# Vector order, last tile chosen alone, weights moved behind the first products, PSUM sums added last

## The chip, the cores and the metric

One core of a Trainium2 chip runs the kernel. The metric is the device time of one execution in microseconds (us). The engines are TensorE (PE), VectorE (DVE), ScalarE (ACT), GpSimd (POOL) and SyncE (SP, here only a DMA queue); each runs its own instruction stream in order and they meet at semaphores.

## The reference

Input `x` is 2 x 512 x 128 (float32), the context 2 x 32 x 96. Two layers, each attention and then a feed-forward part, with residual sums:

```python
x = x + L0_xattn(layernorm(x), ctx)        # one head, 32 keys
x = x + L0_ffn(layernorm(x), gates ...)    # a recurrence of two steps over the batches
x = x + L1_xattn(layernorm(x), ctx, ...)   # 16 heads of 64, 32 keys each
x = x + L1_ffn(layernorm(x), w_gate, W1, b1, W2, b2)
# L1_ffn: gate = softmax(x @ w_gate.T) over 8 experts, the best 2 of each token;
#         out = sum over the two of score * (gelu(x @ W1[e] + b1[e]) @ W2[e] + b2[e])
```

## The kernel before

All order is written out by hand, one function per engine, with semaphores; no planner decides anything. Tokens are cut into 8 tiles of 128 (`t` = 0 to 7; batch `b` has 4). The change touches four stages.

**Attention of layer 1.** Per tile: `scores1(t)` (PE, 128 x 512 scores), `max1`, `shift1` (DVE, subtract the row maxima of the 16 heads), `exp1` (ACT), `sum1`, `reciprocal1` (DVE), the weighting of the probabilities (POOL, line 351), `turn1` (PE, four transposes), the copy of the turned probabilities out of PSUM (ACT, line 403), `attend1` (PE, four products and one for the gate logits), `add1` (DVE, residual and logits). `shifted1` has three buffers, `probs1` and `probs1T` have two. On PE the loop over `t` issues `scores1(t + 4)`, then `attend1(t - 1)`, then `turn1(t)` for t below 6; for t = 6 and 7 the turn comes first. Before tile 0's weighting, POOL's stream has `power(2, 0)` and `power(2, 1)` (lines 329 and 330): the reciprocal deviations of batch 0 and batch 1, each of which waits for `take_moments` of that batch on DVE.

**Choice of experts and places.** `pick(b)` (DVE) compares the 8 logits of each token pairwise and marks the first and the second. PE counts (`totals`, `ranks`), DVE turns ranks into places (`take_rank`, `lay_tiles`, `mark_tiles`), and one-hot matrices `row_hot` are made from `minus_row` on three engines: POOL makes four of batch 0 (after `row_ready` 1, with `power(3, 1)` after the first two) and two of batch 1, ACT four and two, DVE four (`mark_rows`). Their products with `tile_hot` give the list of tokens in each slot, `dest` and `fetch`.

**Slots.** 23 slots of 128 tokens go through one expert each. POOL issues an indirect DMA per slot that gathers the tokens (line 379), and from its thirteenth gather on also one per slot that scatters results to DRAM (line 388), for slots 0 to 18; slots 19 to 22 are summed by PE into two PSUM banks (`give_back`). Per slot DVE normalises (`normalize_slots`), copies the transposed tile (`take_xgT`), stages W1 (`stage_w1`) and scales the result (`take_y`). In slot 0 and 1 the weights of the tokens also pass through: `split_weights`, `mark_parts` (DVE), `turn_both`, `shares`, `second_biases` (PE), `read_weights` (DVE).

**End.** SP and ACT load the scattered results back (`back`, lines 304 and 553; the trace calls the buffer `late`) after the last scatter has landed. DVE adds the two PSUM sums to `x`, then four loaded pieces, and SP stores each batch when its last sum is done.

Of the kernel before, what the change touches and what calls it, by code (L numbers as in the profile page):

```python
# [7 lines left out]
I32 = mybir.dt.int32  # L8
# [52 lines left out]
def two_layers(nc, i, out):  # L61

    ctx = ExitStack()
    with ctx:
# [3 lines left out]
        def sem(name):  # L68
            return ctx.enter_context(nc.semaphore(name))
# [103 lines left out]
        starts = sb("starts", [P, E + 1])  # L173
        begin = sb("begin", [P, B * TOP * T, E])
        begin_at = sb("begin_at", [P, B, TOP, T])
        tile_at = sb("tile_at", [P, B, TOP, T])
        row_hot = sb("row_hot", [P, B, TOP, T, P], F16)
# [80 lines left out]
        gexp_arg, gexp_ready, off_row_ready = sem("gexp_arg"), sem("gexp_ready"), sem("off_row_ready")  # L258
        first_added, row_by_act, normal_ready = sem("first_added"), sem("row_by_act"), sem("normal_ready")
        zeroed, token_in, token_ready, part_ready = sem("zeroed"), sem("token_in"), sem("token_ready"), sem("part_ready")  # L260
# [134 lines left out]
        def _(act):  # L395
# [142 lines left out]
            for n in range(SLOTS):  # L538
                if n == 1:
# [18 lines left out]
        def _(pe):  # L558
# [168 lines left out]
            def attend1(t):  # L727
                pe.wait_ge(p1T_ready, t + 1)
# [4 lines left out]
                o = bank(ATTEND_BANKS[t])  # L733
                for k in range(KC):
                    mm(o[:, 0:WIDE], probs1T[:, t % 2, k, :], val1[:, t // T, k, :], start=(k == 0), stop=False)
                mm(o[:, 0:E], xT[:, t // T, P * (t % T):P * (t % T) + P], wgT[:, :], start=False).then_inc(o1_step, 1)


# [145 lines left out]
            for j in range(SLOTS + 1):  # L884
                if j < SLOTS:
                    product1(j)
                if j == 0:
                    turn_both()
                    shares()
                if j == 1:  # L890
                    second_biases()
                if j + 2 < SLOTS:
                    turn_slots(j + 2)
                if j >= 1:
                    product2(j - 1)
                if j - 2 >= BY_DMA:
                    give_back(j - 2)
# [4 lines left out]
        def _(dve):  # L902
# [195 lines left out]

            def pick(b):

                every = [P, T, E, E]
                dve.wait_ge(added1, T * (b + 1))
                s = logit[:, b]
                done(v.tensor_tensor(lead[:, b], s.unsqueeze(2).to_broadcast(every), s.unsqueeze(3).to_broadcast(every),
                                     ALU.subtract))
                done(v.tensor_tensor(ahead_of[:, b], lead[:, b], outrank.unsqueeze(1).to_broadcast(every), ALU.is_ge))
                done(v.tensor_reduce(standing[:, b], ahead_of[:, b], X, ALU.add))
                v.tensor_scalar(chosen[:, b], standing[:, b], TOP - 0.5, None, ALU.is_lt).then_inc(chosen_ready, 1)
                for k in range(TOP):
                    last = v.tensor_scalar(picked[:, b, k], standing[:, b], float(k), None, ALU.is_equal)  # L1110
                return last

            def take_rank(b):

                r = bank((4, 5)[b])[:, 0:T * E].rearrange("p (t e) -> p t e", e=E)
                dve.wait_ge(rank_psum, b + 1)
                done(v.tensor_tensor(place[:, b], picked[:, b], r.unsqueeze(1).to_broadcast([P, TOP, T, E]), ALU.mult))
                with nc.allow_low_precision(reason="whole numbers under 2**24"):
                    done(v.tensor_reduce(rank[:, b], place[:, b], X, ALU.add))
                done(v.tensor_scalar(whole[:, b], rank[:, b], -P, None, ALU.bitwise_and))  # L1120
                return v.tensor_tensor(minus_row[:, b], whole[:, b], rank[:, b], ALU.subtract)

# [15 lines left out]
            def mark_tiles():  # L1138

                done(v.tensor_tensor(begin[:, :, :], picked[:, :].rearrange("p b k t e -> p (b k t) e"),  # L1140
                                     starts[:, 0:E].unsqueeze(1).to_broadcast([P, B * TOP * T, E]), ALU.mult))
                done(v.tensor_reduce(begin_at[:, :].rearrange("p b k t -> p (b k t)"), begin[:, :, :], X, ALU.add))
                done(v.tensor_tensor(tile_at[:, :], begin_at[:, :], whole[:, :], ALU.add))
                v.tensor_tensor(tile_hot[:, :].rearrange("p b k t n -> p (b k t) n"),
# [85 lines left out]
            mark_rows()  # L1230
# [58 lines left out]
            for b in range(B):  # L1289
                dve.wait_ge(summed, b + 1)  # L1290
                v.tensor_tensor(x[:, b], by_tile(bank(SUM_BANKS[b])), x[:, b], ALU.add).then_inc(first_added, 1)
            for b in range(B):
                for k in range(TOP):
                    dve.wait_ge(back_in[TOP * b + k], 16)
                    if k == 0:
                        dve.wait_ge(first_added, b + 1)
                    else:
                        dve.wait_ge(half_added, b + 1)
                    v.tensor_tensor((x, xn)[k][:, b], by_tile(back[:, k, b]), x[:, b], ALU.add).then_inc(  # L1299
                        (half_added, res_ready)[k], 1)  # L1300

# [92 lines left out]
```

## Time and profile before

| | |
|---|---|
| median of three runs | 145.74 us (145.55 to 146.44) |
| profiled execution | 144.92 us, of which the span in the trace is 143.1 us |
| busy, share of the span | PE 125.3 us (88%), DVE 94.6 (66%), POOL 70.7 (49%), ACT 62.4 (44%) |
| granted TensorE clock, mean | 0.984 |

A row of the timeline has the start in us from the span's start, the duration, the engine, the line of the kernel, the operation, output and inputs by name and shape, the count, and in brackets the idle time of that engine just before it with what released it. A row with x8 merges eight instructions. Idle time of an engine that nothing waits for costs nothing.

### The profile page before, as it was taken

What the parts mean: (1) busy time and instruction counts of PE and PEld (TensorE: products, weight loads), DVE (VectorE), ACT (ScalarE), POOL (GpSimd) and SP (SyncE); (2) the same over time, 40 slices, a digit from 0 to 9 for tenths busy, and PEclk for the clock granted to TensorE, in tenths of its full rate; (3) what the DMA queues carried; (4) which work ended last, traced back from release to release, by engine and by line L of the source; (5) the groups of instructions that cost most, each with busy time, mean ns of one, the idle gap of its engine ahead of it and who ended that gap; (6) DMA issues with size and microseconds to landing.
All of it is one profiled execution on the core that took longest, in us unless ns stands there. A gap on an engine that the chain in (4) does not pass through costs nothing.

```text
span 143.1 us, 3052 instructions
## 1 busy us (share of the span) xinstructions
PE 125.3 (88%) x900; PEld 100.7 (70%) x900; DVE 94.6 (66%) x308; ACT 62.4 (44%) x175; POOL 70.7 (49%) x83
## 2 busy tenths in 40 slices
PE   6998999999999998898771389999999999999930
PEld 2663897645777585786330376999999999999920
DVE  6697775625469999987777832666677776620082
ACT  1202244724627645468924033655556655543000
POOL 0142126000032775494967777877787877771000
PEclk9999999999999999999999779999999999999998
DMA  5999989991030000002202122111122222112603
GB/s 88 369 295 357 235 321 431 364 323 46 0 121 30 0 0 0 2 5 74 76 1 55 42 55 60 56 49 47 48 46 38 55 37 50 54 42 83 230 0 149
DMA packets 7680, 15.51 MB, mean 108 GB/s; under 512 B 1134, under 2 KB 4590, under 8 KB 7408
## 3 DMA queue, kind: packets, MB, share of 16 engines
q1 hardware_dynamic: 5312, 10.99, 22.5%
q0 software_dynamic: 1344, 2.58, 7.9%
q10 hardware_dynamic: 1008, 1.73, 3.8%
q8 instruction: 8, 0.13, 0.4%
q14 instruction: 8, 0.07, 0.1%
HBM read 12.15 MB, written 3.35 MB: 108 GB/s over the span
## 4 chain that ended last, share of the span: by engine, by line
PE 62%; DVE 19%; POOL 8%; issue 6%; DVEq 1%; ACT 0%; POOLq 0%
PE psum L560 58%; PE psum L563 5%; POOL row_hot L363 4%; POOL probs L351 2%; DVE small L1035 2%; DVEq L1238 1%; DVE stats L914 1%; DVE shifted L1042 1%; DVE rows L1299 1%; DVE small L1047 1%; DVE small L1051 1%; DVE v_band L951 1%; POOL rows L358 1%; POOL rows L330 1%; DVE xg L1246 1%
## 5 line engine op out<-in xcount | busy, mean ns | idle before, releaser
L547 ACT ACTIVATE hT<-psum,setup 128x128 f32<-128x128 f32 x92 | 26.2, 368 | 28.1 <-PE psum L560 28.1
L379 POOL DMA_INDIRECT xg<-table,fetch x23 | 22.8, 991 | 7.9 <-issue 5.8
L560 PE MATMUL psum<-xgT,w_now 128*128 128x128 f32 x184 | 25.4, 282 | 0.5 <-DVE xgT L1253 0.5
L560 PE MATMUL psum<-w,hT 128*128 x184 | 24.3, 275 | 0.0
L560 PEld LDWEIGHTS psum<-xgT,w_now 128*128 128x128 f32 x184 | 23.2, 198 | 0.9 <-DVE xgT L1253 0.9
L388 POOL DMA_INDIRECT returned<-y_out,dest x19 | 19.9, 1048 | 5.8 <-issue 4.6
L560 PEld LDWEIGHTS psum<-w,hT 128*128 128x128 f32 x184 | 22.4, 192 | 0.0
L1259 DVE TENSOR_SCALAR y_out<-psum,row_weight 128x128 f32<-128x128 f32 x23 | 8.1, 350 | 18.4 <-PE psum L560 18.2
L329 POOL TENSOR_SCALAR var_eps<-rows 128x4 f32<-128x4 f32 x7 | 1.8, 256 | 32.0 <-DVE rows L917 32.0
L560 PE MATMUL psum<-zeros 128*128 128x512 f16 x54 | 15.2, 424 | 1.2 <-DVE zeros L934 1.2
L1241 DVE COPY w_now<-w 128x512 f32 x23 | 10.0, 434 | 2.9 <-issue 2.3
L563 PE MATMUL psum<-setup,xg 128*128 128x128 f32 x23 | 6.6, 287 | 5.4 <-DVE xg L1246 5.4
L351 POOL TENSOR_TENSOR probs<-shifted,small 128x512 f32<-128x512 f32 x8 | 8.4, 1051 | 5.3 <-DVE small L1051 3.8
L560 PEld LDWEIGHTS psum<-val,probs1T 128*128 128x128 f32 x64 | 7.9, 190 | 4.0 <-ACT probs1T L403 4.0
L560 PE MATMUL psum<-val,probs1T 128*128 128x136 f32 x64 | 9.4, 290 | 1.4 <-ACT probs1T L403 1.4
L560 PE MATMUL psum<-key,xT 128*128 128x32 f32 (+1 forms) x32 | 10.0, 441 | 0.5 <-DVE bias L955 0.4
L560 PEld LDWEIGHTS psum<-zeros 128*128 128x128 f16 x54 | 5.5, 110 | 6.9 <-issue 2.2
L563 PEld LDWEIGHTS psum<-setup,xg 128*128 128x128 f32 x23 | 3.3, 144 | 6.8 <-DVE xg L1246 6.0
L1246 DVE TENSOR_SCALAR xg<-xg 128x128 f32<-128x128 f32 x23 | 8.1, 355 | 0.0
L403 ACT ACTIVATE probs1T<-psum 128x512 f32<-128x512 f32 x8 | 4.8, 597 | 7.6 <-PE psum L563 7.6
L560 PE MATMUL psum<-y_out,late 128*128 128x128 f32 x64 | 7.6, 275 | 0.0
L560 PE MATMUL psum<-xT,gate_T 128*128 128x512 f32 x16 | 7.5, 601 | 0.0
(174 smaller groups left out, 219.7 us busy)
## 6 DMA issues: line engine op xcount, KB each, us to landing
w<-in_w SPq DMA_DIRECT2D x2, 2048.0 KB, 11.8
returned<-nothing SPq DMA_DIRECT2D x1, 1024.0 KB, 10.6
table<-rows SPq DMA_DIRECT2D x2, 260.0 KB, 3.4
xT<-in_xT ACTq DMA_DIRECT2D x2, 256.0 KB, 5.6
late<-in_x SPq DMA_DIRECT2D x2, 256.0 KB, 5.1
gate_T<-in_gate_T ACTq DMA_DIRECT2D x1, 512.0 KB, 9.8
wq<-in_wq SPq DMA_DIRECT2D x1, 512.0 KB, 10.6
wo1T<-in_wo1T SPq DMA_DIRECT2D x1, 512.0 KB, 11.0
```

The lines of the kernel that those rows point to most:

```text
L351: pool.tensor_tensor(probs1[:, t % 2], shifted1[:, t % 3], small1[:, 2, t % 3, :].unsqueeze(2).to_broadcast([P, H, J]), ALU.mult).then_inc ...
L363: last = pool.tensor_scalar(row_hot[:, b, k, t, :], minus_lane[:, :], minus_row[:, b, k, t:t + 1], value[:, b, k, t:t + 1], ALU.is_equal, ...
L379: pool.indirect_dma_start(out=xg[:, j, :], out_offset=None, in_=table, in_offset=bass.IndirectOffsetOnAxis(ap=fetch[:, j:j + 1], axis=0)). ...
L388: pool.indirect_dma_start(out=returned, out_offset=bass.IndirectOffsetOnAxis(ap=dest[:, n:n + 1], axis=0), in_=y_out[:, n, :], in_offset=N ...
L403: return nc.scalar.activation(o, x, ACT.Copy)
L547: nc.scalar.activation(hT[:, n % 3, c, :], bank((5, 7)[n % 2])[:, P * c:P * c + P], ACT.Gelu, bias=b1[:, bass.ds(which, 1), c]).then_inc(g ...
L560: return nc.tensor.matmul(o, lhsT, rhs, start=start, stop=stop, skip_group_check=True)
L563: return nc.tensor.transpose(o, x, ident[0:k, 0:k])
L1035: v.tensor_reduce(small1[:, 0, t % 3, :], bank(SCORE_BANKS[t % 4]).rearrange("p (h j) -> p h j", j=J), X, ALU.max).then_inc(max1_done, 1)
L1241: v.tensor_copy(w1_now[:, n % 3, :], w1[:, bass.ds(which[n], 1), :].rearrange("d e f -> d (e f)")).then_inc(w1_ready, 1)
L1246: v.tensor_scalar(xg[:, n, 0:D], xg[:, n, 0:D], xg[:, n, D:D + 1], xg[:, n, D + 1:D + 2], ALU.subtract, ALU.mult).then_inc(normal_ready, 1)
L1259: v.tensor_scalar(y_out[:, n, :], bank(n % 2)[:, 0:D], row_weight[:, n:n + 1], 1.0 / UNIT, ALU.mult, ALU.mult).then_inc(y_ready, 1)
```

## The change

In the attention loop DVE issues `max1(t + 1)` and `shift1(t + 1)` together and `sum1(t)`, `reciprocal1(t)` after them (before: two tiles ahead, with `sum1` between the maximum and the shift); `take_moments(1, x)` moves from before `sum1(0)` to the start of t = 2. ACT copies the turned probabilities of tile t before, not after, `exp1(t + 2)`. `pick` takes a range of tiles: batch 1 is chosen as three tiles before the last `add1`, and its last tile alone after it. Batch 0's rank is taken after that, and batch 1's tiles and rows come from sums with the expert's start (`take_places`). `split_weights` moves behind `normalize_slots(0)`, `mark_parts` behind the preparation of slots 0 to 2, and the products for weights and biases one slot later and behind `product2`. At the end the four loaded pieces are added first and the PSUM sums last. POOL's and SP's streams are not edited.

```diff
@@ ScalarE, attention loop
             for t in range(B * T):
-                if t + 2 < B * T:
-                    exp1(t + 2)
-                if t == B * T - 1:
-                    spread1(T)
                 act.wait_ge(p1T_psum, t + 1)
                 if t >= 2:
                     act.wait_ge(o1_step, t - 1)
                 copy(probs1T[:, t % 2], bank(6 - t % 2)).then_inc(p1T_ready, 1)
+                if t + 2 < B * T:
+                    exp1(t + 2)
+                if t == B * T - 2:
+                    spread1(T)
@@ ScalarE, slots: bothT copied at n == 2 instead of n == 1
@@ TensorE, slots
                 if j < SLOTS:
                     product1(j)
-                if j == 0:
-                    turn_both()
-                    shares()
-                if j == 1:
-                    second_biases()
                 if j + 2 < SLOTS:
                     turn_slots(j + 2)
                 if j >= 1:
                     product2(j - 1)
+                if j == 1:
+                    turn_both()
+                    shares()
+                if j == 2:
+                    second_biases()
@@ VectorE, attention loop
-            dve.wait_ge(x2_ready, 2)
-            take_moments(1, x)
             sum1(0)
             reciprocal1(0)
-            max1(2)
-            shift1(2)
             for t in range(1, B * T):
-                if t + 2 < B * T:
-                    max1(t + 2)
+                if t == 2:
+                    dve.wait_ge(x2_ready, 2)
+                    take_moments(1, x)
+                if t + 1 < B * T:
+                    max1(t + 1)
+                    shift1(t + 1)
                 if 3 <= t <= 5:
                     stats1(t - 3)
                 sum1(t)
                 if 3 <= t <= 5:
                     moments1(t - 3)
-                if t + 2 < B * T:
-                    shift1(t + 2)
                 reciprocal1(t)
-                if 2 <= t <= 4:
+                if 2 <= t < B * T - 1:
                     add1(t - 2)
                 if t == 5:
-                    add1(T - 1)
                     stats1(T - 1)
                     moments1(T - 1)
@@ VectorE, choice
-            add1(T)
-            done(pick(0))
+            done(pick(0, range(T)))
             add1(T + 1)
             add1(T + 2)
-            take_rank(0).then_inc(row_ready, 1)
+            done(pick(1, range(T - 1)))
             add1(T + 3)
-            done(pick(1))
+            done(pick(1, range(T - 1, T)))
+            take_first_rank()
             lay_tiles()
-            take_rank(1).then_inc(row_ready, 1)
+            take_places()
+            mark_tiles()
             dve.wait_ge(row_ready, B)
-            mark_tiles()
             mark_rows()
+            def take_places():      # new; take_first_rank is take_rank(0)
+                dve.wait_ge(rank_psum, B)
+                done(v.tensor_tensor(slot_of[:, :], psum[:, 4:6, 0:T * E].rearrange("p b (t e) -> p b t e", e=E),
+                                     starts[:, 0:E].unsqueeze(1).unsqueeze(1).to_broadcast([P, B, T, E]), ALU.add))
+                for b in range(B):
+                    last = v.tensor_tensor(begin[:, b], picked[:, b], ...slot_of[:, b]..., ALU.mult)
+                done(last)
+                done(v.tensor_reduce(begin_at[:, :], begin[:, :], X, ALU.add))
+                done(v.tensor_scalar(tile_at[:, :], begin_at[:, :], -P, None, ALU.bitwise_and))
+                v.tensor_tensor(minus_row[:, 1], tile_at[:, 1], begin_at[:, 1], ALU.subtract).then_inc(row_ready, 1)
@@ VectorE, slots
             take_weights()
+            normalize_slots(0)
             split_weights()
-            normalize_slots(0)
-            mark_parts()
             take_xgT(0)
             normalize_slots(1)
             stage_w1(1)
-            for n in range(2, FIRST_ROWS):
-                normalize_slots(n)
-            read_weights()
+            take_xgT(1)
+            normalize_slots(2)
+            normalize_slots(3)
+            stage_w1(2)
+            mark_parts()
             for j in range(SLOTS + 1):
-                if j + 1 < SLOTS:
+                if 1 <= j < SLOTS - 1:
                     take_xgT(j + 1)
-                if j + 2 < SLOTS:
+                if 1 <= j < SLOTS - 2:
                     stage_w1(j + 2)
+                if j == 1:
+                    read_weights()
                 if j >= 1:
                     take_y(j - 1)
@@ VectorE, end
             for b in range(B):
-                dve.wait_ge(summed, b + 1)
-                v.tensor_tensor(x[:, b], by_tile(bank(SUM_BANKS[b])), x[:, b], ALU.add).then_inc(first_added, 1)
-            for b in range(B):
                 for k in range(TOP):
                     dve.wait_ge(back_in[TOP * b + k], 16)
...
+                    v.tensor_tensor(x[:, b], by_tile(back[:, k, b]), x[:, b], ALU.add).then_inc(half_added, 1)
+            for b in range(B):
+                dve.wait_ge(summed, b + 1)
+                dve.wait_ge(half_added, TOP * B)
+                v.tensor_tensor(xn[:, b], by_tile(bank(SUM_BANKS[b])), x[:, b], ALU.add).then_inc(res_ready, 1)
```

## Rows read from the trace of the kernel before

**Rows 1.** Page, chain of work that ended last: share of the span by engine.
```profile
PE 62%; DVE 19%; POOL 8%; issue 6%; DVEq 1%; ACT 0%; POOLq 0%
```
**Rows 2.** Timeline of GpSimd at the start of the attention loop.
```profile
45.47 0.23 POOL L329 TENSOR_SCALAR var_eps<-rows 128x4 f32<-128x4 f32 x1 [4.22 <-DVE rows L917]
46.79 1.05 POOL L351 TENSOR_TENSOR probs<-shifted,small 128x512 f32<-128x512 f32 x1
```
**Rows 3.** Timeline of VectorE at the start of the attention loop.
```profile
43.50 0.69 DVE L1042 TENSOR_TENSOR shifted<-psum,small 128x512 f32<-128x512 f32 x1
44.10 0.86 DVE L914 BATCH_NORM_STATS2 stats<-rows 128x6 f32<-128x128 f32 x4
...
45.30 0.65 DVE L1047 TENSOR_REDUCE small<-shifted 128x16 f32<-128x512 f32 x1
...
46.15 0.63 DVE L1035 TENSOR_REDUCE small<-psum 128x16 f32<-128x512 f32 x1
```
**Rows 4.** Timeline of TensorE: turn of tile 0; attend of tile 2, turn of tile 3.
```profile
48.33 0.60 PE L563 MATMUL psum<-setup,probs 128*128 128x128 f32 x4
...
54.74 1.18 PE L560 MATMUL psum<-val,probs1T 128*128 128x136 f32 x8
...
55.90 0.63 PE L563 MATMUL psum<-setup,probs 128*128 128x128 f32 x4
```
**Rows 5.** Timeline of ScalarE: copy of tile 2, exponential of tile 5, copy of tile 5.
```profile
54.08 0.60 ACT L403 ACTIVATE probs1T<-psum 128x512 f32<-128x512 f32 x1 [1.28 <-PE psum L563]
54.57 0.71 ACT L489 ACTIVATE shifted<-shifted,rstd 128x512 f32<-128x512 f32 x1
...
61.55 0.60 ACT L403 ACTIVATE probs1T<-psum 128x512 f32<-128x512 f32 x1 [1.28 <-PE psum L563]
```
**Rows 6.** Timeline of GpSimd: weighting of tiles 6 and 7.
```profile
60.50 2.24 POOL L351 TENSOR_TENSOR probs<-shifted,small 128x512 f32<-128x512 f32 x2 [0.51 <-DVE small L1051]
```
**Rows 7.** Timeline of VectorE: rank of batch 0, add of tile 7, choice of batch 1.
```profile
65.31 0.21 DVE L1117 TENSOR_TENSOR place<-picked,psum 128x64 f32<-128x64 f32 x1
...
66.34 0.30 DVE L1058 TENSOR_TENSOR rows<-psum,rows 128x136 f32<-128x136 f32 x1 [0.16 <-PE psum L560]
66.68 0.42 DVE L1104 TENSOR_TENSOR lead<-rows 128x256 f32<-128x256 f32 x1
...
68.23 0.25 DVE L1110 TENSOR_SCALAR picked<-standing 128x32 f32<-128x32 f32 x2
```
**Rows 8.** Timeline of GpSimd: row marks, first gather, last scatter.
```profile
66.29 1.83 POOL L363 TENSOR_SCALAR row_hot<-minus_lane,minus_row,setup 128x128 f16<-128x128 f16 x2 [2.06 <-DVE minus_row L1121]
...
69.41 3.42 POOL L363 TENSOR_SCALAR row_hot<-minus_lane,minus_row,setup 128x128 f16<-128x128 f16 x4
74.06 1.23 POOL L379 DMA_INDIRECT xg<-table,fetch  x1 [1.23 <-DVE fetch L1155]
...
128.25 0.98 POOL L388 DMA_INDIRECT returned<-y_out,dest  x1 [0.30 <-issue]
```
**Rows 9.** Timeline of VectorE (first row) and TensorE (second) before the first slot.
```profile
79.32 1.35 DVE L1195 TENSOR_TENSOR part_hot<-tile_hot,piece 128x1104 f16<-128x1104 f16 x1
79.46 0.33 PE L563 MATMUL psum<-setup,xg 128*128 128x128 f32 x1 [3.97 <-DVE xg L1246]
```
**Rows 10.** Busy time by windows: stretch, length, engines, granted clock, DMA share, GB/s.
```profile
81.00:82.00 1.00, 0.82 (x4) 0.82 (x5) 0.97 (x4) 0.00 (x0) 0.69 (x2) 0.50 0.28 50
```
**Rows 11.** Timeline of VectorE: second PSUM sum, last sum of all.
```profile
137.15 0.69 DVE L1291 TENSOR_TENSOR rows<-psum,rows 128x512 f32<-128x512 f32 x1 [0.20 <-PE psum L560]
...
139.94 0.69 DVE L1299 TENSOR_TENSOR xn<-late,rows 128x512 f32<-128x512 f32 x1
```
**Rows 12.** Lines 304 (loads back, SP's two) and 308 (stores of the result, landing).
```profile
L304 SPq DMA_DIRECT2D late<-returned x2: 339/386/434, 130.4 to 130.8; - x2
DMA to landing us min/median/max: 3.0/3.4/3.9
DMA to landing us min/median/max: 2.0/2.1/2.2
```

More of the change, by code:

```diff
@@ L538, in _ @@
             for n in range(SLOTS):
-                if n == 1:
+                if n == 2:
                     act.wait_ge(both_psum, 1)
@@ L727, in attend1 @@
             def attend1(t):
-                pe.wait_ge(p1T_ready, t + 1)
                 if t >= 6:
@@ L733, in attend1 @@
                 o = bank(ATTEND_BANKS[t])
+                pe.wait_ge(p1T_ready, t + 1)
                 for k in range(KC):
                     mm(o[:, 0:WIDE], probs1T[:, t % 2, k, :], val1[:, t // T, k, :], start=(k == 0), stop=False)
-                mm(o[:, 0:E], xT[:, t // T, P * (t % T):P * (t % T) + P], wgT[:, :], start=False).then_inc(o1_step, 1)
+                last = mm(o[:, 0:E], xT[:, t // T, P * (t % T):P * (t % T) + P], wgT[:, :], start=False)
+                last.then_inc(o1_step, 1)
             def ranks(b, o):
@@ L1088, in _, with pick @@
                     moments1(t - 3)
-                if t + 2 < B * T:
-                    shift1(t + 2)
                 reciprocal1(t)
-                if 2 <= t <= 4:
+                if 2 <= t < B * T - 1:
                     add1(t - 2)
                 if t == 5:
-                    add1(T - 1)
                     stats1(T - 1)
                     moments1(T - 1)
[L1099 to L1104, printed above, removed]
-                                     ALU.subtract))
-                done(v.tensor_tensor(ahead_of[:, b], lead[:, b], outrank.unsqueeze(1).to_broadcast(every), ALU.is_ge))
-                done(v.tensor_reduce(standing[:, b], ahead_of[:, b], X, ALU.add))
-                v.tensor_scalar(chosen[:, b], standing[:, b], TOP - 0.5, None, ALU.is_lt).then_inc(chosen_ready, 1)
+            def pick(b, tiles):
+                t0, t1 = tiles[0], tiles[-1] + 1
+                every = [P, t1 - t0, E, E]
+                dve.wait_ge(added1, T * b + t1)
+                s = logit[:, b, t0:t1]
+                done(v.tensor_tensor(lead[:, b, t0:t1], s.unsqueeze(2).to_broadcast(every), s.unsqueeze(3).to_broadcast(every),
+                                     ALU.subtract))
+                done(v.tensor_tensor(ahead_of[:, b, t0:t1], lead[:, b, t0:t1], outrank.unsqueeze(1).to_broadcast(every),
+                                     ALU.is_ge))
+                done(v.tensor_reduce(standing[:, b, t0:t1], ahead_of[:, b, t0:t1], X, ALU.add))
+                last = v.tensor_scalar(chosen[:, b, t0:t1], standing[:, b, t0:t1], TOP - 0.5, None, ALU.is_lt)
+                if t1 == T:
+                    last.then_inc(chosen_ready, 1)
@@ L1109, in pick, with take_first_rank @@
                 for k in range(TOP):
-                    last = v.tensor_scalar(picked[:, b, k], standing[:, b], float(k), None, ALU.is_equal)
+                    last = v.tensor_scalar(picked[:, b, k, t0:t1], standing[:, b, t0:t1], float(k), None, ALU.is_equal)
                 return last
[L1113 to L1117, printed above, removed]
+            def take_first_rank():
+                r = bank(4)[:, 0:T * E].rearrange("p (t e) -> p t e", e=E)
+                dve.wait_ge(rank_psum, 1)
+                done(v.tensor_tensor(place[:, 0], picked[:, 0], r.unsqueeze(1).to_broadcast([P, TOP, T, E]), ALU.mult))
@@ L1118, in take_rank @@
                 with nc.allow_low_precision(reason="whole numbers under 2**24"):
-                    done(v.tensor_reduce(rank[:, b], place[:, b], X, ALU.add))
-                done(v.tensor_scalar(whole[:, b], rank[:, b], -P, None, ALU.bitwise_and))
-                return v.tensor_tensor(minus_row[:, b], whole[:, b], rank[:, b], ALU.subtract)
+                    done(v.tensor_reduce(rank[:, 0], place[:, 0], X, ALU.add))
+                done(v.tensor_scalar(whole[:, 0], rank[:, 0], -P, None, ALU.bitwise_and))
@@ new lines, in take_first_rank @@
+                v.tensor_tensor(minus_row[:, 0], whole[:, 0], rank[:, 0], ALU.subtract).then_inc(row_ready, 1)
+            def take_places():
[3 more added lines that the diff above has]
+                for b in range(B):
+                    last = v.tensor_tensor(begin[:, b], picked[:, b], slot_of[:, b].unsqueeze(1).to_broadcast([P, TOP, T, E]),
+                                           ALU.mult)
+                done(last)
+                with nc.allow_low_precision(reason="whole numbers under 2**24"):
+                    done(v.tensor_reduce(begin_at[:, :], begin[:, :], X, ALU.add))
+                done(v.tensor_scalar(tile_at[:, :], begin_at[:, :], -P, None, ALU.bitwise_and))
+                v.tensor_tensor(minus_row[:, 1], tile_at[:, 1], begin_at[:, 1], ALU.subtract).then_inc(row_ready, 1)
@@ L1138, in mark_tiles @@
             def mark_tiles():
[L1140 to L1143, printed above, removed]
                 v.tensor_tensor(tile_hot[:, :].rearrange("p b k t n -> p (b k t) n"),
@@ L1289, in _ @@
             for b in range(B):
-                dve.wait_ge(summed, b + 1)
-                v.tensor_tensor(x[:, b], by_tile(bank(SUM_BANKS[b])), x[:, b], ALU.add).then_inc(first_added, 1)
-            for b in range(B):
                 for k in range(TOP):
                     dve.wait_ge(back_in[TOP * b + k], 16)
[L1295 to L1300, printed above, removed]
+                    if k > 0:
+                        dve.wait_ge(half_added, TOP * b + k)
+                    v.tensor_tensor(x[:, b], by_tile(back[:, k, b]), x[:, b], ALU.add).then_inc(half_added, 1)
[3 more added lines that the diff above has]
+                v.tensor_tensor(xn[:, b], by_tile(bank(SUM_BANKS[b])), x[:, b], ALU.add).then_inc(res_ready, 1)
 NAMES = ["x", "xT", "setup0", "setup1", "setup2", "gate_T", "wq1", "wk1", "wv1", "wo1T", "wo1", "bo1", "w1", "w2", "b2", "token"]
```

9 lines of the change are left out of this document (5 added, 4 removed).

## Prediction

> **What bounds the kernel now.** The chain of work that ended last comes first: PE has most of it, with DVE and POOL [rows 1]. That share averages stages with different limits, so the timelines of the four stages that are edited follow, engine by engine; each gives what ends the last wait there.
>
> Attention loop. ACT copies tile 2's turned probabilities at 54.08, PE attends from 54.74, turns the next tile at 55.90, and the copy of tile 5 is at 61.55, so a tile takes (61.55 - 54.08) / 3 = 2.49 us [rows 4, 5]. That is a ring of copy to attend (0.66), attend (1.16) and turn to copy (0.67). ACT sits idle 1.28 ahead of each copy and waits for the turn: the exponential is not in the copy's way [rows 5]. At the loop's start POOL waits for DVE's moments of batch 1: its stream has that reciprocal deviation ahead of tile 0's weighting, 1.32 us between them [rows 2].
>
> Choice. POOL starts its marks at 66.29, 0.98 after DVE's first rank step at 65.31, and works to 69.41 + 3.42 = 72.83. The fetch list, the first gather (74.06) and all slots come behind it [rows 7, 8].
>
> Slots. POOL's gathers and scatters run from 74.06 to 128.25 + 0.98 = 129.23, 42 issues at 1.31 us each, the last after a gap of 0.30 only [rows 8]. Loads back are issued at 130.4 and land 3.0 to 3.9 later [rows 12]. PE's chain ends beside it: its second sum is read at 137.15, the last sum ends at 139.94 + 0.69 = 140.63, and the span at 143.1 [rows 11].
>
> **Step 1, attention loop, start.** Moving the moments removes nothing from DVE, it moves POOL. By the new order DVE has tile 1's shift at 43.50, sum of tile 0 at 44.10, maximum of tile 2 at 44.95 (sum and reciprocal take 46.15 - 45.30 = 0.85), its shift at 45.61 (0.63 and a gap of 0.03), sum of tile 1 at 46.21 (a shift is followed after 44.10 - 43.50 = 0.60), moments at 47.06 [rows 3]. From moments to POOL's start is 45.47 - 44.10 = 1.37, so POOL starts at 48.43 and weights tile 0 at 48.43 + 1.32 = 49.75 instead of 46.79 [rows 2, 3]. It takes 1.05, and 0.06 later PE turns: 50.86 instead of 48.33 [rows 2, 4]. The ring starts **2.53 late**. Queued behind POOL's wait are all eight weightings; DVE's shift of tile 3 waits for the first of them and ACT's copies for the turns. ACT's exponential of tile 2 now stands behind the copy of tile 0, so DVE also waits for it. Bounds: 1.3 (only the part of the 2.96 that the sums on DVE gain is lost, as PE has scores to do) to 3.0 (all of it). I take 2.5, the worked value.
>
> **Step 2, ring.** Nothing in the ring is removed: PE's order is the same and each part waits for the one before. Five tiles at 2.49 bring the copy of tile 5 to 61.55 + 2.53 = 64.08. **No gain, no loss** (DVE's adjacent maximum and shift cost it a gap of about 0.1 a tile, which is its slack in the ring; bounds -0.5 to +0.5 over five tiles).
>
> **Step 3, last two tiles.** Before, POOL weights tiles 6 and 7 back to back from 60.50 [rows 6], as their exponentials were issued ahead. Now tile 7's stands behind the copy of tile 5: exponential at 64.08 + 0.49 = 64.57, 0.71 long [rows 5]; sum and reciprocal to about 66.30 (0.93 with a gap of 0.09); weighting, 1.05 long, 66.38 to 67.43 [rows 2]; turn 67.49; attend of tile 6 at 67.96 (0.47 for four transposes), of tile 7 at 69.13 (1.16) [rows 4]. Its result is there at 70.4. DVE has by then taken tile 6 at 69.2 and started to choose three tiles. The four-tile choice took 68.23 + 0.25 - 66.68 = 1.80 [rows 7]; three tiles are priced 1.6, between 1.35 (by size) and 1.80. So tile 7 is added at 69.2 + 0.3 + 1.6 = 71.1 instead of 66.34 [rows 7]: **4.76 late in all**, 2.2 of it from this step. Where the two exponentials were hidden after all, 2.2 would be saved; the row of tile 6 and 7 back to back speaks against that.
>
> **Step 4, choice.** Choosing one tile has three chained steps on 64 elements, each 0.21 and a gap, as the rank step has, then the marks: about 1.1 instead of 1.80. With 0.34 from add to choice the rank step stands at 71.1 + 0.34 + 1.1 = 72.54 and POOL's marks at 73.52 [rows 7]. Before it was 66.29: **7.2 late**. The gain of 0.7 and the shorter place chain go to DVE; but batch 0's rank, which POOL and ACT need first, now comes behind the last choice. In the trace it stood 66.34 - 65.31 = 1.03 ahead of the last add, now 1.44 behind: 2.47 lost. POOL then needs its 6.54 (66.29 to 72.83) unchanged, six marks and a reciprocal deviation [rows 8], ends at 80.1, and gathers start 7.2 late. Nothing hides it: ACT's and DVE's marks end earlier. Bounds: 6.3 and 8.2. The table written to DRAM moves with POOL's second deviation and stays early enough, as now.
>
> **Step 5, slots.** Part_hot leaves the way of the first copy (1.35), and PE's first turn, which sat 3.97 idle, comes about 1.2 earlier because the weights' pieces are behind it [rows 9]. Products for weights and biases are moved, not removed. At 81 us PE works at the lower of its clock levels (0.50, 1.2 GHz) after that idle time [rows 10]; a shorter idle can only help. PE's chain gains 0 to 2.5 (I take 1.9). It costs and brings **nothing**: the cover is POOL's queue of 42 issues, whose last scatter gates the loads back. Without that cover it would be worth its 1.9.
>
> **Step 6, end**, in the old clock. Of SP's two loads, the first lands at 130.4 + 3.0 = 133.4, the second at 130.8 + 3.9 = 134.7 [rows 12]. An independent sum of this size follows after 0.60, a dependent one after 0.69 and a gap of 0.03. Batch 0's second piece is added at 134.8, batch 1's two at 135.4 and 136.1, the PSUM sums at 136.8 and 137.4, ending at 138.1 instead of 140.63: -2.5. PE is ready for the later by 137.15 even if step 5 brings nothing [rows 11]. The price: the two stores are issued 0.6 apart, not 1.4, and can meet. They landed after 2.0 and 2.2 apart from each other; four loads together landed after 3.0 to 3.9 for SP's two [rows 12]. So the meeting costs 0 to 0.9; stores of half that load are nearer the lower end, 0.2 taken. **-2.3**, bounds -2.6 and -1.6.
>
> By the Trainium skill ("DMA: Bandwidth & Descriptors", Specifications) HBM allows a core some 358 GB/s; 256 KB then take 0.73 us by this estimate, 0.12 more than the distance of the two stores. With 0.12 in place of 0.2 the result would be 0.1 lower.
>
> **Sum.** +7.2 - 2.3 = +4.9. Profiled execution 144.92 (span 143.1 and 1.8 around it) gives 149.8. It lies 0.82 under the median of the runs shown, 145.74; against that, 150.6. Ends of all bounds together (6.3 - 2.6 and 8.2 - 1.6): 149.4 and 152.3.
>
> **The rivals.**
> (a) PE's chain, not POOL's queue, sets the end, so that step 5 counts: 7.2 - 2.3 - 1.9, 148.7. For it: PE leads the chain [rows 1]. Against: the loads back wait for POOL's last scatter, which no slot edit moves. 0.07.
> (b) POOL's late start of marks is hidden: marks of DVE end last. DVE's own marks would be about 4.4 late, total +2.1, 147.8. Against: POOL's six marks take 6.54 wherever they start. 0.05.
> (c) Clock: PE has holes at about 48.5 to 50.9 and while POOL marks rows, after which the level may fall to 0.50 as it had by 81 us [rows 10]. Ring products at half the clock cost 1.2 a tile for one tile, total 151.8. For it: the hole before 79.46 was 3.97 [rows 9], against 2.4 here. 0.10.
> (d) The other side, faster: the period of the ring. Place: steps 2 and 3, if DVE's early shift and ACT's copy ahead of the exponential shorten each tile. Price: 0.5 us for each 0.1 off the period over five tiles. It decides once the 4.9 and another 1.5 are regained: 1.28 a tile, a period of 1.21; 144.3 then. Against: attend alone takes 1.16 and ACT idled 1.28 ahead of its copies. 0.05.
> (e) No measurable change: POOL does not hold the first weighting back and a faster ring pays for the rank, 145.7. Against: the wait of 4.22 is plain in the trace [rows 2]. 0.07.
>
> **Numbers.** The forecast as worked has 0.66 and gives 150.6, own range 149.4 to 152.3. The range, 148.5 to 152.3, takes in (a) and (c) and leaves out (b), (d), (e). A measurement of this kernel tells 1% from no change. Slower by over 1%: 0.66 + 0.10 + 0.07 + 0.05 = 0.88; within 1%: 0.07; faster: 0.05.
>
> **What would show it.** In the changed kernel's trace: POOL's reciprocal deviation at about 48.4 and first weighting near 49.8 with DVE idle about 2 us before tile 3's shift (step 1); copies still 2.5 apart (step 2); weightings of tiles 6 and 7 apart by 2, last add at 71 (step 3); POOL's first marks at 73.5, first gather at 81.3 (step 4); 55.2 from first gather to last scatter as before (step 5); both PSUM sums behind the four pieces, the last sum ending 7.7 after the loads back are issued instead of 10.2 (step 6). Copies under 2 apart, or POOL's first mark before 70, would make the forecast wrong, as would a first weighting near 46.8.

## The result

The changed kernel takes 152.47 us (median of four, 151.86 to 153.85) where the kernel before, beside it, takes 146.09. The ratio is 1.046, 95% interval 1.036 to 1.057: slower. (Some executions of any kernel here run some per cent longer at a lower granted clock; the ratios leave them out, the medians do not.) The prediction said 150.6 and a range of 148.5 to 152.3; sign right, size 1.9 short, range missed by 0.2. The profiled execution took 152.09 (span 150.3), 7.2 more than the 144.92 before.

The rows of GpSimd at the start of the attention loop answer to [rows 2]. The traces reach this loop up to 0.9 us apart (VectorE's shift of tile 1 starts between 42.96 and 43.86), so distances inside one trace are compared.

```profile
48.10 0.23 POOL L330 TENSOR_SCALAR var_eps<-rows 128x4 f32<-128x4 f32 x1 [7.20 <-DVE rows L918]
49.42 1.05 POOL L352 TENSOR_TENSOR probs<-shifted,small 128x512 f32<-128x512 f32 x1
...
64.03 1.05 POOL L352 TENSOR_TENSOR probs<-shifted,small 128x512 f32<-128x512 f32 x1 [1.83 <-DVE small L1052]
66.15 1.17 POOL L352 TENSOR_TENSOR probs<-shifted,small 128x512 f32<-128x512 f32 x1 [1.08 <-DVE small L1052]
```

The wait of 4.22 ahead of the deviation has become 7.20, and the weightings of tiles 6 and 7, back to back before [rows 6], are 2.1 apart. On VectorE of the same kernel (shift of tile 1 first) the two new waits stand right behind it:

```profile
43.15 0.69 DVE L1043 TENSOR_TENSOR shifted<-psum,small 128x512 f32<-128x512 f32 x1
...
50.57 0.69 DVE L1043 TENSOR_TENSOR shifted<-psum,small 128x512 f32<-128x512 f32 x1 [1.99 <-POOL probs L352]
52.45 0.69 DVE L1048 TENSOR_REDUCE small<-shifted 128x16 f32<-128x512 f32 x1 [1.19 <-ACT shifted L490]
...
71.00 0.30 DVE L1059 TENSOR_TENSOR rows<-psum,rows 128x136 f32<-128x136 f32 x1
...
72.46 0.22 DVE L1119 TENSOR_TENSOR place<-picked,psum 128x64 f32<-128x64 f32 x1
```

Tile 7 is added at 71.00 (before 66.34 [rows 7]) and the first rank step comes 1.46 behind it instead of 1.03 ahead. GpSimd's marks and queue, against [rows 8]:

```profile
73.45 1.71 POOL L364 TENSOR_SCALAR row_hot<-minus_lane,minus_row,setup 128x128 f16<-128x128 f16 x2 [4.63 <-DVE minus_row L1123]
...
76.74 3.12 POOL L364 TENSOR_SCALAR row_hot<-minus_lane,minus_row,setup 128x128 f16<-128x128 f16 x4
81.12 1.23 POOL L380 DMA_INDIRECT xg<-table,fetch  x1 [1.25 <-DVE fetch L1167]
...
87.67 0.94 POOL L380 DMA_INDIRECT xg<-table,fetch  x1 [0.30 <-issue]
88.91 2.13 POOL L380 DMA_INDIRECT xg<-table,fetch  x1 [0.30 <-issue]
...
136.19 0.98 POOL L389 DMA_INDIRECT returned<-y_out,dest  x1 [0.31 <-issue]
```

One gather takes 2.13 instead of 0.94. The product that VectorE computes meanwhile, the same kernel:

```profile
88.85 1.29 DVE L1207 TENSOR_TENSOR part_hot<-tile_hot,piece 128x1104 f16<-128x1104 f16 x1
```

And the end, VectorE's sums and the landing of SP's two loads back (to [rows 11] and [rows 12]):

```profile
142.21 0.69 DVE L1309 TENSOR_TENSOR rows<-late,rows 128x512 f32<-128x512 f32 x1 [2.52 <-DMA late<-returned]
144.23 2.09 DVE L1309 TENSOR_TENSOR rows<-late,rows 128x512 f32<-128x512 f32 x3 [1.32 <-DMA late<-returned]
146.43 1.29 DVE L1313 TENSOR_TENSOR xn<-psum,rows 128x512 f32<-128x512 f32 x2
```
```profile
L305 SPq DMA_DIRECT2D late<-returned x2: 341/778/1214, 138.4 to 138.8; - x2
DMA to landing us min/median/max: 3.8/4.6/5.4
```

VectorE waits for the second load until 144.2 and has five sums behind it. The 7.2 us by which the span grew divide so: first gather 74.06 to 81.12, **+7.06**; first gather to the end of the last scatter 55.17 to 56.05, **+0.88**; loads' issue to the last sum's end 10.19 to 9.34 (147.72 - 138.38), **-0.85**; last sum to the span's end 2.47 to 2.58, +0.11. From the last scatter to the loads' issue it is 1.21 in both. The prediction had +7.2, 0 and -2.3. A second trace of the kernel before, at the end of the next section, shows how far its first one can stand for it.

### The profile page after: what moved, and what is told of

It is laid out like the page before. It is cut to its first block, busy times and chain, and to the rows that moved or that the text cites. A ratio compares the mean times of both kernels' runs of the same rounds, so it can differ in the third digit from the quotient of the medians.

```text
span 150.3 us, 3058 instructions
## 1 busy us (share of the span) xinstructions
PE 126.7 (84%) x900; PEld 101.2 (67%) x900; DVE 96.4 (64%) x313; ACT 62.5 (42%) x175; POOL 71.5 (48%) x83
## 3 DMA queue, kind: packets, MB, share of 16 engines
q0 software_dynamic: 1344, 2.58, 7.7%
## 4 chain that ended last, share of the span: by engine, by line
PE 52%; DVE 16%; POOL 14%; issue 7%; DMA 5%; ACT 2%; DVEq 1%; POOLq 1%; SPq 0%; ACTq 0%
PE psum L561 46%; PE psum L564 6%; POOL returned L389 5%; DMA late<-returned 4%; POOL row_hot L364 3%; POOL xg L380 2%; POOL probs L352 1%; DMA returned<-y_out,dest 1%; DVE shifted L1043 1%; DVE rows L1309 1%; DVE small L1048 1%; DVE small L1036 1%; DVE stats L915 1%; POOLq L64 1%; POOL rows L331 1%
## 5 line engine op out<-in xcount | busy, mean ns | idle before, releaser
L380 POOL DMA_INDIRECT xg<-table,fetch x23 | 24.4, 1063 | 7.9 <-issue 5.8
L561 PE MATMUL psum<-xgT,w_now 128*128 128x128 f32 x184 | 25.9, 286 | 0.3 <-DVE xgT L1265 0.3
L561 PEld LDWEIGHTS psum<-xgT,w_now 128*128 128x128 f32 x184 | 23.7, 201 | 1.2 <-issue 0.8
L389 POOL DMA_INDIRECT returned<-y_out,dest x19 | 19.1, 1007 | 5.8 <-issue 4.6
L561 PE MATMUL psum<-zeros 128*128 128x512 f16 x54 | 16.3, 450 | 1.2 <-DVE zeros L935 1.2
L561 PEld LDWEIGHTS psum<-zeros 128*128 128x128 f16 x54 | 6.0, 118 | 7.9 <-issue 4.1
L564 PE MATMUL psum<-setup,probs 128*128 128x128 f32 x34 | 5.7, 284 | 4.6 <-POOL probs L352 4.2
L564 PEld LDWEIGHTS psum<-setup,probs 128*128 128x128 f32 x34 | 4.1, 153 | 6.2 <-POOL probs L352 5.4
```

Source lines behind the costliest of these rows:

```text
L380: pool.indirect_dma_start(out=xg[:, j, :], out_offset=None, in_=table, in_offset=bass.IndirectOffsetOnAxis(ap=fetch[:, j:j + 1], axis=0)). ...
L389: pool.indirect_dma_start(out=returned, out_offset=bass.IndirectOffsetOnAxis(ap=dest[:, n:n + 1], axis=0), in_=y_out[:, n, :], in_offset=N ...
L561: return nc.tensor.matmul(o, lhsT, rhs, start=start, stop=stop, skip_group_check=True)
L564: return nc.tensor.transpose(o, x, ident[0:k, 0:k])
```

## The experiments

Medians below are of all runs; ratios are against the kernel before on the same chip, where it took 145.5 to 145.8.

**Moments back.** Step 1 undone.

```diff
+            dve.wait_ge(x2_ready, 2)
+            take_moments(1, x)
             sum1(0)
             reciprocal1(0)
             for t in range(1, B * T):
-                if t == 2:
-                    dve.wait_ge(x2_ready, 2)
-                    take_moments(1, x)
```


> The changed kernel with the moments of batch 1 back ahead of the first sum. My theory: GpSimd's first weighting returns from 49.4 to about 46.4, all copies come 2.5 earlier, and the time falls by 2.5 (0.35 of that spread may be lost in the waits behind): 152.5 to about 149.8. Rival: the copy that now stands ahead of the exponential of tile 2 holds the start by itself, so the time stays within 0.5 of the changed kernel.

Measured 149.85, ratio 1.027 (1.021 to 1.033). VectorE's shift of tile 1, then GpSimd, of this kernel:

```profile
43.73 0.69 DVE L1043 TENSOR_TENSOR shifted<-psum,small 128x512 f32<-128x512 f32 x1
...
45.71 0.23 POOL L330 TENSOR_SCALAR var_eps<-rows 128x4 f32<-128x4 f32 x1 [4.21 <-DVE rows L918]
46.02 1.04 POOL L331 TENSOR_TENSOR rstd<-var_eps,setup 128x4 f32<-128x4 f32 x1
47.03 1.05 POOL L352 TENSOR_TENSOR probs<-shifted,small 128x512 f32<-128x512 f32 x1
...
79.40 1.23 POOL L380 DMA_INDIRECT xg<-table,fetch  x1 [1.55 <-DVE fetch L1166]
```

The wait is 4.21 again and 1.9% of the time, 2.8 us, is back (2.5 to 2.7 expected). In the traces the first gather starts 35.67 after tile 1's shift (79.40 - 43.73), in the changed kernel 37.97 (81.12 - 43.15): 2.3 are back there. The moved moments alone cost that, through GpSimd's stream, in which nothing was edited. The rival, no more than 0.5, is out.

**Rank early.** `take_first_rank` back to its old place.

```diff
             add1(T + 2)
+            take_first_rank()
             done(pick(1, range(T - 1)))
             add1(T + 3)
             done(pick(1, range(T - 1, T)))
-            take_first_rank()
             lay_tiles()
```


> The changed kernel with batch 0's rank taken ahead of the choice of the three tiles, as before the change. My theory: GpSimd's row marks start 3 earlier and, held once by the second reciprocal deviation, end 1.9 earlier, though the last add comes 0.8 later; time 152.5 to about 150.6. Rival: marks of ScalarE or VectorE end last and the time falls by under 0.7.

Measured 150.15, ratio 1.028 (1.023 to 1.033). GpSimd, of this kernel:

```profile
70.97 1.62 POOL L364 TENSOR_SCALAR row_hot<-minus_lane,minus_row,setup 128x128 f16<-128x128 f16 x2 [1.50 <-DVE minus_row L1123]
73.83 0.20 POOL L327 TENSOR_SCALAR var_eps<-rows 128x4 f32<-128x4 f32 x1 [1.23 <-ACT late L498]
```

From the first weighting (50.07) to the first gather (79.80) it is 29.73, in the changed kernel 81.12 - 49.42 = 31.70: 1.97 less, as expected, with the one stop of 1.23 for the second deviation. The medians differ by 2.3; the rest is within the scatter of the runs.

**The end alone.** The kernel before with the pieces added first, PSUM sums last (the diff's hunk "VectorE, end" only).


> The kernel before with the four loaded pieces added first and the PSUM sums last, nothing else. Forecast of the prediction's step 6: 2.3 faster than before, 143.4. Rival, from the trace of the changed kernel: the pieces are not there when the prediction puts them (its second landed 5.4 after the issue, not 3.9), five sums stand behind the second landing where three did, and the gain is 0 to 0.8 or a loss of up to 1.4.

Measured 144.39, ratio 0.990 (0.987 to 0.994): 1.4 faster, under the 2.3 of step 6. The traced execution took 148.18, far from this median, so its end is not read.

**The changed kernel with the old end.** The same hunk undone.


> The changed kernel with the old order of the end (PSUM sums first). If the sums' order is worth the 2.3 of step 6 it is 2.3 slower than the changed kernel, 154.8. If, as the trace of the changed kernel suggests, the second loaded piece lands late and only three sums then stand behind it instead of five, it is up to 1.4 faster, 151.1. The landing times of the loads back tell which.

Measured 151.10, ratio 1.037 (1.031 to 1.042), 1.4 under the changed kernel. The two intervals overlap, so the times alone do not show that the new order loses here; the traces do. The first gather and the last scatter of GpSimd, VectorE's end, and the landings of this kernel:

```profile
81.70 1.23 POOL L381 DMA_INDIRECT xg<-table,fetch  x1 [1.53 <-DVE fetch L1168]
...
136.72 0.98 POOL L390 DMA_INDIRECT returned<-y_out,dest  x1 [0.30 <-issue]
...
142.65 0.69 DVE L1307 TENSOR_TENSOR rows<-psum,rows 128x512 f32<-128x512 f32 x1 [2.33 <-PE psum L562]
...
146.34 0.69 DVE L1315 TENSOR_TENSOR xn<-late,rows 128x512 f32<-128x512 f32 x1
```
```profile
L306 SPq DMA_DIRECT2D late<-returned x2: 340/702/1063, 138.9 to 139.3; - x2
DMA to landing us min/median/max: 3.4/4.2/5.1
```

The last sum ends 147.03 - 138.91 = 8.12 after the loads' issue, with the new order 9.34: the order that gains 1.4 in the kernel before costs 1.2 in the changed one. TensorE's first sum is read 3.74 after the loads' issue, where it was 136.26 - 130.44 = 5.82 before, 2.1 closer. Only 1.25 of this is TensorE's: its sum is read 142.65 - 81.70 = 60.95 after the first gather, before 62.20. The other 0.83 is the queue, which takes 56.00 from the first gather to the end of the last scatter, before 55.17, and so brings the loads later. In the old order only TensorE's part is a gain, since there TensorE and not the load ended the last wait.

**The slots' moves alone**, on the kernel before (hunks "slots" of VectorE, TensorE, ScalarE).


> The kernel before with the slots' weight work moved as in the change, nothing else. The prediction's step 5: nothing, 145.8, as GpSimd's queue covers it. What the traces now suggest: the end in the old order waits for TensorE's sums, which come 2.1 earlier against the loads back, while one gather stands still 1.2 behind the part_hot product on VectorE; net 0.9 faster, 144.9. If it is 0.3 or less, the prediction's step 5 stands.

Ten runs, median 144.71, ratio 0.993 (0.990 to 0.996): 1.0 faster. So step 5 does change the time. The runs fall in two groups, four at 143.64 to 143.98 and six at 144.69 to 145.27, about 1.0 apart. The traced execution took 144.73 and so is of the slower group, though the gather beside its product takes 0.94; what makes the groups stays open.

**The slots' moves and the end together**, on the kernel before.


> The kernel before with both the slots' moves and the new order of the end, front unchanged. If the two gains add, 0.9 + 1.4 faster: 143.5. My theory is that they serve the same wait and exclude each other: with TensorE early, the new order only puts two more sums behind the last load, so it is 0 to 0.4 slower than before, 145.8 to 146.2, and about 1.2 slower than the slots' moves alone.

Median 145.74, ratio 0.997 (0.993 to 1.001): no gain. Ratios of 0.990 and 0.993 alone would give 0.983 if they added, outside this interval. VectorE, of this kernel:

```profile
136.00 0.69 DVE L1297 TENSOR_TENSOR rows<-late,rows 128x512 f32<-128x512 f32 x1 [1.71 <-DMA late<-returned]
137.80 2.09 DVE L1297 TENSOR_TENSOR rows<-late,rows 128x512 f32<-128x512 f32 x3 [1.11 <-DMA late<-returned]
```

With TensorE early the pieces are the late ones, and the new order puts all of the remaining work behind them.

**Part_hot twice.** The changed kernel with `done(mark_parts(False))` ahead of `mark_parts()`.


> The changed kernel with the part_hot product of VectorE computed twice in a row. If this product holds up the gather that is issued beside it (2.13 instead of 0.95 in the changed kernel), then either that gather takes about 3.4 or the next one also takes some 2, and GpSimd's queue ends 1.2 later: about 153.6. If the long gather has another cause, it stays at 2.1 alone, its place unchanged, and the time is within 0.3 of the changed kernel.

Median 153.14, ratio 1.050 (1.044 to 1.056). In its trace no gather is long, so neither branch of the expectation came out; that the cost doubles was not shown. But the starts tell something. GpSimd's gather and VectorE's product, of this kernel:

```profile
91.70 0.95 POOL L380 DMA_INDIRECT xg<-table,fetch  x1 [0.30 <-issue]
...
91.73 2.65 DVE L1207 TENSOR_TENSOR part_hot<-tile_hot,piece 128x1104 f16<-128x1104 f16 x2
```

Here the gather starts first. The twelve traces in which the product is in one piece, side by side:

| gather's start less product's start | gather takes | product takes | kernels |
|---|---|---|---|
| -0.03 | 0.95 | 1.31 each | this one |
| 0.00 to 0.03 | 0.94 to 0.95 | 1.35 to 1.37 | before (both traces), the end alone, the slots' moves alone |
| 0.04 to 0.13 | 2.08 to 2.17 | 1.29 to 1.30 | changed, moments back, rank early, old end, slots' moves and end, attention back, sums between |

In each of the seven long cases the gather ends 0.90 to 0.92 after the product's end (in the changed kernel 91.04 and 90.14): it stands still until the product is done and then takes about its usual time. The other way round there is next to no wait: with the gather issued first or at most 0.03 behind, the product takes at most 0.08 more. A hundredth of a us, between 0.03 and 0.04, divides the two. No kernel was traced both ways.

**Attention back.** VectorE's and ScalarE's attention loop as before, the rest changed.


> The changed kernel with the whole attention loop of VectorE and ScalarE as before; choice, slots and end stay changed. By the prediction's steps 1 to 3 (4.8 for the last add, of which 0.6 is the choice of three tiles ahead of it) the first gather comes 4.2 earlier than in the changed kernel, at about 76.9, and the time falls to 148.3. Rival: the choice has hidden part of the attention's loss, as the marks start only when all of it is done; then it falls by less than 3.

Median 148.88. The ratio is 1.013 (1.005 to 1.022), from two of its four runs, 146.54 and 148.45. Against 1.046 that is 3.3%, 4.8 us, where 4.2 were expected; but the two intervals leave anything from 2 to 7.5, so the times do not exclude the rival (under 3). The trace speaks against it. VectorE's shift of tile 1 and GpSimd's first gather:

```profile
43.33 0.69 DVE L1043 TENSOR_TENSOR shifted<-psum,small 128x512 f32<-128x512 f32 x1
...
77.54 1.23 POOL L380 DMA_INDIRECT xg<-table,fetch  x1 [1.63 <-DVE fetch L1170]
```

From one to the other it is 34.21, in the changed kernel 37.97: 3.8 less.

**Sums between.** On the kernel before with the slots' moves, the end in a third order.

```diff
+            for b in range(B):
+                dve.wait_ge(back_in[TOP * b], 16)
+                v.tensor_tensor(x[:, b], by_tile(back[:, 0, b]), x[:, b], ALU.add).then_inc(half_added, 1)
+            for b in range(B):
+                dve.wait_ge(summed, b + 1)
+                dve.wait_ge(half_added, b + 1)
+                v.tensor_tensor(x[:, b], by_tile(bank(SUM_BANKS[b])), x[:, b], ALU.add).then_inc(half_added, 1)
+            for b in range(B):
+                dve.wait_ge(back_in[TOP * b + 1], 16)
+                dve.wait_ge(half_added, B + b + 1)
+                v.tensor_tensor(xn[:, b], by_tile(back[:, 1, b]), x[:, b], ALU.add).then_inc(res_ready, 1)
```


> The kernel before with the slots' moves and an end in a third order: the first piece of each batch, then the two PSUM sums, then the second piece of each batch. Only two sums then stand behind the second load and none behind TensorE alone. From the traces (second load 4.3 to 5.8 after the issue, TensorE's sums 3.7 and 4.6 after it) the last sum ends 7.0 to 7.2 after the loads' issue, against 10.2 before: 3.0 faster, less 1.2 where one gather stands still; 142.5 to 143.9. Rival (the order of the end does not matter once TensorE is early): as with the slots' moves alone, 144.7.

Median 144.09, ratio 0.987 (0.982 to 0.991), runs from 142.39 to 144.72. The median is 0.2 above the range expected, and the interval overlaps that of the slots' moves alone, so the rival is not excluded by the times. The issue of SP's loads and VectorE's last sums of this kernel:

```profile
132.65 0.82 SPq L304 DMA_DIRECT2D late<-returned  x2
...
138.46 1.28 DVE L1302 TENSOR_TENSOR xn<-late,rows 128x512 f32<-128x512 f32 x2
```

The last sum ends 139.74 - 132.65 = 7.09 after the issue, inside the 7.0 to 7.2 expected. The traced execution has the long gather, and its loads are issued 1.9 after the last scatter, not 1.2.

**Sums between, part_hot split** into four products of 128 x 276, one after another.


> The same with the part_hot product in four instructions instead of one. If a gather stands still because VectorE holds one long product, no gather can take over some 1.5, the time no longer comes in two groups 1.2 apart, and the median is 142.5 to 143.2. If the long gather has another cause it appears here too and the median is that of the unsplit kernel.

Median **142.20**, ratio 0.977 (0.975 to 0.980), runs 141.87 to 143.02. This beats both kernels; under the unsplit one the median is 1.9, of which the traces put 1.0 in GpSimd's queue (first gather to the end of the last scatter 56.50 and 55.49) and 0.7 in the time from there to the loads' issue, for which the split gives no reason. GpSimd, VectorE's product and end of this kernel:

```profile
82.21 1.17 POOL L379 DMA_INDIRECT xg<-table,fetch  x1 [0.30 <-issue]
...
82.14 1.49 DVE L1197 TENSOR_TENSOR part_hot<-tile_hot,piece 128x276 f16<-128x276 f16 x4
...
134.95 1.29 DVE L1297 TENSOR_TENSOR rows<-late,rows 128x512 f32<-128x512 f32 x2 [1.62 <-DMA late<-returned]
136.16 1.28 DVE L1301 TENSOR_TENSOR rows<-psum,rows 128x512 f32<-128x512 f32 x2
137.36 1.28 DVE L1305 TENSOR_TENSOR xn<-late,rows 128x512 f32<-128x512 f32 x2
```

The gather again starts 0.07 behind a product, and takes 1.17: it waits for one short product, not for 1.29. The four products take VectorE 0.2 more than the one.

**The changed kernel with part_hot split.**


> The changed kernel with the part_hot product in four instructions. By the same reasoning the gather of 2.1 is gone and the time falls by 1.1 to about 151.4; if the long gather is not from that product, no change, 152.5.

Median 151.42, ratio 1.041 (1.037 to 1.045); the gather that starts 0.04 behind the first product takes 1.21. The time is 1.05 under the changed kernel's, but the two intervals overlap; that the long gather is gone is shown by the trace alone.

**The kernel before, once more.**


> The kernel before, unchanged, for a second trace of it. If loads back that land late (5 and more after the issue) come only with the changed kernels, its second loads land after about 4.3 again; if they come from execution to execution, 4 to 6 may be seen. Its time is 145.7 either way, as they are hidden.

145.78. Landing of its loads back, lines 304 (SP's) and 553 (ScalarE's):

```profile
DMA to landing us min/median/max: 2.6/2.9/3.1
```
```profile
DMA to landing us min/median/max: 3.4/4.4/5.4
```

The unchanged kernel also has a load that lands after 5.4, so late loads are not of the change's making. Over the traces the slowest of the four loads landed 4.2 to 6.1 after its issue; what makes it differ from one execution to the next stays open.

First gather, last scatter, SP's loads, first PSUM sum and last sum of this trace:

```profile
73.75 1.23 POOL L379 DMA_INDIRECT xg<-table,fetch  x1 [1.23 <-DVE fetch L1155]
...
128.41 0.98 POOL L388 DMA_INDIRECT returned<-y_out,dest  x1 [0.30 <-issue]
...
130.59 0.82 SPq L304 DMA_DIRECT2D late<-returned  x2
...
137.11 0.69 DVE L1291 TENSOR_TENSOR rows<-psum,rows 128x512 f32<-128x512 f32 x1 [2.33 <-PE psum L560]
...
140.80 0.69 DVE L1299 TENSOR_TENSOR xn<-late,rows 128x512 f32<-128x512 f32 x1
```

TensorE's sum is read 63.36 after the first gather here, in the first trace 62.20, and the last sum ends 10.90 after the loads' issue, there 10.19. So the end of the kernel before, which waits for TensorE, is itself a sample. The granted clock differs too. The windows from 84 to 86, first trace and this one (stretch, length, busy times of PE, PEld, DVE, ACT, POOL, granted clock, DMA share, GB/s):

```profile
84.00:86.00 2.00, 1.62 (x19) 1.31 (x16) 1.33 (x5) 0.79 (x4) 1.39 (x3) 1.00 0.16 42
...
84.00:86.00 2.00, 1.74 (x11) 1.45 (x9) 1.44 (x6) 0.50 (x3) 1.62 (x2) 0.50 0.26 67
```

The lower level lasts until 84 in one and beyond 86 in the other. That this makes the 1.2 us is likely but was not tested.

## Why the prediction missed

Step 1 (GpSimd held by the moved moments): held. The distance from tile 1's shift to the first weighting was to grow by 2.96; it went from 46.79 - 43.50 = 3.29 to 49.42 - 43.15 = 6.27, 2.98 more. (The trace runs 0.35 ahead at this point.) The experiment with the moments back returns 2.8 by the runs and 2.3 by the traces.

Step 2 (ring unchanged): nearly. The copies stand 2.49 to 2.56 apart (51.22 for tile 0, 63.86 for tile 5: 12.64 over five, where 12.45 was worked), inside the bounds.

Step 3 (last two tiles): held; weightings 2.12 apart, last add 4.66 later by the clock of the traces, 5.0 with the 0.35, against 4.76. Attention back gave 4.8 us by two runs and 3.8 by the trace.

Step 4 (choice, rank late): held; marks start 7.16 later by the traces' clocks, 7.2 was worked, and 1.97 of it came back with the rank early. Rival (b), that a late start of GpSimd's marks is hidden, is excluded by that.

Step 5 (slots: nothing) failed twice. It named GpSimd's queue as the cover and priced the queue at its old length, though the step moves a 1.3 us product of VectorE to where another gather is issued. The row of that product was there [rows 9], and beside it, in the same trace, a gather that was issued 0.01 behind it. The gather costs 1.1 to 1.2 more where it falls behind the product's start, and the queue, first gather to the end of the last scatter, took 56.05 instead of 55.17. And the gain of TensorE (its first sum 1.25 earlier after the first gather than in the first trace of the kernel before, 2.4 than in the second) was hidden only under the assumption that the end's new order was in place as sized; by itself the step gains 1.0 net.

By the Trainium skill ("SBUF — State Buffer", SBUF: two separate sides) VectorE and GpSimd share one pair of ports, and of an operation of VectorE with two inputs in SBUF and one of GpSimd that reads SBUF the one that starts first has it for its whole length. The traces agree where the product is first: the gather ends 0.90 to 0.92 after it. Where the gather is first, or at most 0.03 behind, they do not: it lasts 0.94 to 0.95, and the product beside it takes 1.31 to 1.37, against 1.29 to 1.30 otherwise, so neither waits for the other's whole length. That an indirect DMA counts as such an operation, and that the ports are the place, was not tested; the traces show only who waits for whom.

Step 6 (the end, -2.3) is the term that was mis-sized: it measured -0.85 against the first trace of the kernel before (10.19 to 9.34 from the loads' issue to the last sum's end) and -1.56 against the second (10.90), outside its bounds of -2.6 and -1.6, the second time by 0.04. Landings were taken from one execution, the second of SP's at 0.4 + 3.9 after the first issue. It was 0.4 + 5.4 here, 0.4 + 3.1 in another trace of the kernel before. From the second landing the working was right (five sums, 3.5: 144.21 to 147.72). A cost that has cover in the trace of before, as these landings had, shows a sample and not a bound; the change took the cover away. And steps 5 and 6 were priced one by one though both shorten the wait for TensorE's sums: 0.993 and 0.990 alone, 0.997 together. Rival (a), that step 5 counts for 1.9, did not come about with the end as changed; with the old end 1.0 of it comes through on the kernel before.

So +7.2 was right for the front: 7.06 against the first trace of the kernel before, 7.37 against the second. What stands behind the first gather brought +0.1 against the first (0.88 - 0.85 + 0.11) and -1.1 against the second (0.41 - 1.56 + 0.08), and not -2.3. On the median of 145.74 that gives 152.9 or 152.0 in place of 150.6, on either side of the measured 152.47.

Rival (c) put the clock in the ring of the attention loop, and there it played no part: after the hole ahead of tile 0's turn the granted clock was still 1.00 at 51, in the first of these rows of the changed kernel (columns as above):

```profile
51.00:52.00 1.00, 1.00 (x5) 0.35 (x4) 0.26 (x1) 0.78 (x2) 1.00 (x2) 1.00 0.00 0
80.00:81.00 1.00, 0.99 (x10) 0.48 (x11) 0.55 (x3) 0.00 (x0) 0.00 (x0) 0.50 0.00 0
88.00:90.00 2.00, 2.00 (x12) 2.00 (x11) 2.00 (x4) 0.50 (x2) 1.70 (x2) 0.50 0.30 67
```

At 80, behind GpSimd's marks, it was 0.50 (the lower level, 1.2 GHz), while TensorE ran its warming products; from 88 to 90 it was 0.50 again, in the first slots' products. That may delay TensorE, but in the traced end of this kernel VectorE waited for the loads and not for TensorE.

## What to carry to other kernels

Before an instruction is moved later on one engine, find who waits for it in the other streams, also the unedited ones, and what stands behind that wait: here 1.3 us of statistics held all of GpSimd's work and cost 2.3 to 2.8. Two edits that shorten the same wait are one gain, not two, and when one side becomes early the order that favours the other side turns into a loss; so measure over several executions what comes last before choosing what to add last. A long VectorE product of two tensors beside a queue of indirect DMAs can be cheaper in pieces: the gather beside it took 1.17 to 1.21 instead of 2.08 to 2.17.

## What was not expected of the hardware

An indirect DMA of 0.95 us took 2.08 to 2.17 when it was issued 0.04 to 0.13 behind the start of a 128 x 1104 product of two tensors on VectorE, and 0.94 to 0.95 when issued 0.03 or less behind it; with the product in four parts it took 1.17 to 1.21. The product was held up by no more than 0.08 in any of these. The same 256 KB loads, four at once, had their slowest land 4.2 to 6.1 after the issue from trace to trace.
